# A router's logits as extra columns of attention's matmuls

## The edit

The centred router weights (8 columns) are multiplied by the transposed output projection once, at the start of the first expert stage, and put behind the columns of `wo`; the weights themselves are put behind the columns of `wv`. So the values' matmul, whose input is the normalised row, yields 8 columns that, times the row's standard deviation (`keep`) and plus a bias, are the residual's share of the logits, and the output projection yields the share of attention. The addition that makes x2 adds them too. The transposes of x2, the router's matmuls and their copies go away. In VectorE's and ScalarE's slots `heads` stands further ahead: on VectorE ahead of `low_queries` and `turned`, on ScalarE ahead of `keys_by_token`. The diff, cut to its core:

```diff
+            dve.wait_ge(centred, 1)
+            ch.link(nc.vector.tensor_copy(c["w_hi"]["v"][:, :, D:], wgc[:, :, 0:E]))
+            split_low(nc, c["w_lo"]["v"][:, :, D:], wgc[:, :, 0:E], c["w_hi"]["v"][:, :, D:])
...
+                act.wait_ge(wo_rated, 1)
+                nc.scalar.copy(c["w_hi"]["o"][:, :, D:], rated(ps_up[1])).then_inc(wo_hi, 1)
...
+                dve.wait_ge(wo_turned, 1)
+                nc.vector.tensor_copy(wo_t[:].rearrange("p j d -> p (j d)"), ps_up[1][:]).then_inc(wo_t_ready, 1)
...
+                dve.wait_ge(wo_hi, 1)
+                split_low(nc, c["w_lo"]["o"][:, :, D:], rated(ps_up[1]), c["w_hi"]["o"][:, :, D:]).then_inc(wo_lo, 1)
...
+                pe.wait_ge(next_in, 16 * len(w_next))
+                for j in range(KD):
+                    for k in range(KD):
+                        last = nc.tensor.transpose(ps_up[1][:, (j * KD + k) * P:(j * KD + k + 1) * P],
+                                                   next_raw[3][:, k, j * P:(j + 1) * P], c["ident"][:])
+                last.then_inc(wo_turned, 1)
+                pe.wait_ge(wo_t_ready, 1)
+                for k in range(KD):
+                    for j in range(KD):
+                        last = nc.tensor.matmul(ps_up[1][:, k * E:(k + 1) * E], wo_t[:, j, k * P:(k + 1) * P],
+                                                c["wgc"][:, j, 0:E], start=(j == 0), stop=(j == KD - 1),
+                                                skip_group_check=True)
+                last.then_inc(wo_rated, 1)
             pe.wait_ge(normed, 1)
...
-        xb, xr, x2 = (several(2, n, [P, TPB, D]) for n in ("xb", "xr", "x2"))
+        xb = several(2, "xb", [P, TPB, D])
+        xr, x2 = (several(2, n, [P, TPB, D + E]) for n in ("xr", "x2"))
+        keep = several(2, "keep", [P, TPB])
...
-            def rows3(b, half):
-                act.wait_ge(t3_done, 2 * b + half + 2)
-                nc.scalar.copy(xt3[:, :, half * 2 * P:(half + 1) * 2 * P],
-                               ps_t[:].rearrange("p k t i -> p k (t i)")).then_inc(xt3_ready, 1)
-
-            def by_expert(b):
-                act.wait_ge(lt_done, b + 2)
-                nc.scalar.copy(lt[:], ps_r[:, D:D + P]).then_inc(lt_ready, 1)
-
-            def logits_out(b):
-                act.wait_ge(lg_done, b + 2)
-                nc.scalar.copy(c["logits"][:, b + 1, :].rearrange("p (t e) -> p t e", e=E),
-                               of_experts(ps_r[:, D:D + P])).then_inc(lg_ready, 1)
+
...
                 scores(q, j % 2)
+                if not first:
+                    heads(q - 1, (j - 1) % 2)
                 keys_by_token(q + 1, (j + 1) % NV)
-                if t < 2 and not first:
-                    rows3(b - 1, t)
                 if t >= 2:
                     turned(b + 2, s, t - 2)
-                if t == 3:
-                    logits_out(b - 1)
-                if not first:
-                    heads(q - 1, (j - 1) % 2)
-                if t == 2:
-                    by_expert(b - 1)
                 if t in (1, 2):
                     keys(b + 1, 1 - s, t - 1)
                 if t in (0, 2):
                     normalised(b + 2, s, t // 2)
 
-            act.wait_ge(b_in, 16 * 4)
+            act.wait_ge(b_in, 16 * 5)
             root(0)
...
-            def values(q, v):
+            def values(q, v, s, t):
+
                 dve.wait_ge(v_done, q + 1)
+                nc.vector.scalar_tensor_tensor(xr[s][:, t, D:], ps_w[0][:, D:D + E], keep[s][:, t:t + 1], lg_bias[:],
+                                               ALU.mult, ALU.add)
...
-                nc.vector.tensor_tensor(x2[s][:, t, :], ps_r[:, 0:D], xr[s][:, t, :], ALU.add).then_inc(x2_ready, 1)
+                nc.vector.tensor_tensor(x2[s][:, t, :], ps_r[:, 0:D + E], xr[s][:, t, :], ALU.add).then_inc(x2_ready, 1)
                 dve.wait_ge(x2_ready, q + 2)
-                ch.link(nc.vector.bn_stats(stats3[:], x2[s][:, t, :]))
+                ch.link(nc.vector.bn_stats(stats3[:], x2[s][:, t, 0:D]))
                 step_past(dve, c["passed"])
                 last = nc.vector.bn_aggr(mv3b[:, t, :], stats3[:])
                 if t == TPB - 1:
                     ch.link(last)
                     ch.link(nc.vector.tensor_copy(mv3[:, bass.ds(TPB * b, TPB), :], mv3b[:]))
...
             def slot(ch, r, j, first=False):
                 q, b, s, t = place(r, j)
+                nxt = (j + 1) // TPB % 2
                 scores(q, j % 2)
+                if t == 3:
+                    ch.link(nc.vector.tensor_copy(keep[s][:], sd2[:]))
+                if j <= NR - 1 and not first:
+                    running_state(r, j - 1)
+                if not first:
+                    heads(q - 1, (j - 1) % 2)
                 if t in (1, 2):
                     low_queries(b + 1, 1 - s, t - 1)
-                if j <= NR - 1 and not first:
-                    running_state(r, j - 1)
                 if t >= 2:
                     turned(b + 2, s, t - 2)
-                if not first:
-                    heads(q - 1, (j - 1) % 2)
-                values(q + 1, (j + 1) % NV)
+                values(q + 1, (j + 1) % NV, nxt, (j + 1) % TPB)
                 if t == 0:
                     roots_in(ch, b + 2)
                 if t in (0, 1):
...
+            ch.link(nc.vector.tensor_copy(keep[1][:], sd2[:]))
+            dve.wait_ge(b_in, 16 * 5)
+            for k in range(KD):
+                last = nc.vector.tensor_scalar(bo_w[:, k, :], c["wgc"][:, k, 0:E], bo_c[:, k:k + 1], None, ALU.mult)
+            last.then_inc(bo_rated, 1)
             for k in range(KD):
...
+            dve.wait_ge(bias_done, 1)
+            nc.vector.tensor_copy(lg_bias[:], ps_r[:, D:D + E]).then_inc(bias_taken, 1)
...
-                    last = three(nc, ps_w[0][:, 0:D], xth[s][:, k, pos], xtl[s][:, k, pos],
+                    last = three(nc, ps_w[0][:, 0:D + E], xth[s][:, k, pos], xtl[s][:, k, pos],
...
-                    last = three(nc, ps_r[:, 0:D], oth[p][:, k, :], otl[p][:, k, :],
+                    last = three(nc, ps_r[:, 0:D + E], oth[p][:, k, :], otl[p][:, k, :],
...
-                if t < 2 and not first:
-                    if t == 0:
-                        pe.wait_ge(xtl_ready, 2 * b + 4)
-                    else:
-                        pe.wait_ge(xt3_ready, 2 * b + 1)
-                    turn_rows3(b - 1, 1 - s, t)
-                if first:
-                    pe.wait_ge(xtl_ready, 4)
-                if t == 2:
-                    pe.wait_ge(xt3_ready, 2 * b + 2)
-                    turn_rows(b + 2, 0)
-                if t == 3:
-                    pe.wait_ge(xtl_ready, 2 * b + 5)
-                    turn_rows(b + 2, 1)
-                    pe.wait_ge(kd_ready, q + 2)
-                    nc.tensor.transpose(ps_r[:, D:D + P], lt[:], c["ident"][:]).then_inc(lg_done, 1)
-
-                if t == 2:
-                    pe.wait_ge(kd_ready, q + 2)
-                    logits_by_expert(nc, c["wgc"], ps_r[:, D:D + P], xt3).then_inc(lt_done, 1)
+                if t == 0:
+                    pe.wait_ge(xtl_ready, 2 * b + 4)
+                if t >= 2:
+                    pe.wait_ge(xtl_ready, 2 * b + 2 + t)
+                    turn_rows(b + 2, t - 2)
 
                 pe.wait_ge(ss_dve, 2 * q + 1)
                 values(nxt, (j + 1) % TPB)
@@ -1383,10 +1393,6 @@
                     pe.wait_ge(ss_act, 2 * q + 2)
...
-                    if t == 2:
-                        pe.wait_ge(lt_ready, b + 1)
-                    if t == 3:
-                        pe.wait_ge(lg_ready, b + 1)
...
+                last = nc.tensor.matmul(ps_r[:, D:D + E], all_ones[:], bo_w[:, k, :], start=(k == 0), stop=(k == KD - 1))
+            last.then_inc(bias_done, 1)
...
-            pe.wait_ge(xt3_ready, 2 * NB + 1)
-            turn_rows3(NB - 1, 1, 1)
-            pe.wait_ge(xt3_ready, 2 * NB + 2)
-            logits_by_expert(nc, c["wgc"], ps_r[:, D:D + P], xt3).then_inc(lt_done, 1)
-            pe.wait_ge(lt_ready, NB + 1)
-            nc.tensor.transpose(ps_r[:, D:D + P], lt[:], c["ident"][:]).then_inc(lg_done, 1)
...
-            "w_hi": {n: sb(f"w{n}h", [P, KD, D], F32R) for n in "qkvo"},
-            "w_lo": {n: sb(f"w{n}l", [P, KD, D], F32R) for n in "qkvo"},
+            "w_hi": {n: sb(f"w{n}h", [P, KD, D + (E if n in "vo" else 0)], F32R) for n in "qkvo"},
+            "w_lo": {n: sb(f"w{n}l", [P, KD, D + (E if n in "vo" else 0)], F32R) for n in "qkvo"},
```

More of the change, by code:

```diff
@@ L597, in moe @@
         next_in, next_hi = sem("next_in"), sem("next_hi")
+        wo_turned, wo_t_ready, wo_rated, wo_hi, wo_lo = (sem(n) for n in ("wo_turned", "wo_t_ready", "wo_rated", "wo_hi", "wo_lo"))
+        wo_t = sb("wo_t", [P, KD, D]) if w_next else None
+        rated = lambda bank: bank[:, 0:KD * E].rearrange("p (k e) -> p k e", e=E)
         block = ctx.enter_context(nc.Block())
@@ L641, in _ @@
                 pool.wait_ge(next_hi, n + 1)
```

(64 more changed lines are left out.)

## The program it belongs to

```python
def _layernorm(x, axis=-1, eps=1e-05):
    m = jnp.mean(x, axis=axis, keepdims=True)
    v = jnp.var(x, axis=axis, keepdims=True)
    return (x - m) / jnp.sqrt(v + eps)
...
    # attention: x is (8, 1024, 256), 16 heads of 16
    q = (x @ Wq.T + bq).reshape(B, L, H, hd).transpose(0, 2, 1, 3)      # k, v alike
    scores = jnp.einsum('bhqd,bhkd->bhqk', q, k)
    scores = scores * causal[None, None] * decay                        # decay = gamma ** position of the query
    out = jnp.einsum('bhqk,bhkd->bhqd', scores, v)
    return out.transpose(0, 2, 1, 3).reshape(B, L, D) @ Wo.T + bo
...
    # experts: 8 of 256 -> 1024 -> 256, top two of each token
    logits = tokens.astype(jnp.float32) @ wg.astype(jnp.float32)
    gates = jax.nn.softmax(logits, axis=-1)
    idx1 = jnp.argmax(gates, axis=-1)
    logits_no1 = jnp.where(mask1 > 0, -jnp.inf, logits)
    idx2 = jnp.argmax(logits_no1, axis=-1)
    ...
    h = jax.nn.gelu(jnp.einsum('ecd,edf->ecf', disp, w_gate), approximate=False)
    eo = jnp.einsum('ecf,efd->ecd', h, w_down).reshape(Ee * C, Dd)
...
x = x + 0.5 * _L0_ffn_ref(_layernorm(x), wg, w_gate, w_down)
x = x + _L0_attn_ref(_layernorm(x), Wq, bq, Wk, bk, Wv, bv, Wo, bo, gamma)
x = x + 0.5 * _L0_ffn_ref(_layernorm(x), wg, w_gate, w_down)
```

## Where the time went without the edit

| what | value |
|---|---|
| time, median of 3 runs | 2246.93 us |
| the profiled execution's own time | 2245.46 us |
| its span | 2243.7 us |
| TensorE matmuls busy | 2033.0 us (91%) |
| VectorE busy | 1449.3 us (65%) |
| ScalarE busy | 852.2 us (38%) |
| GpSimd busy | 1211.2 us (54%) |

### One profiled run, no edit

One profiled execution on the slowest core, in us unless ns is written; L12 is line 12 of the kernel. 1 busy time (PEld: TensorE's weight loads), 2 busy tenths in 40 slices (PEclk: granted clock), 3 DMA queues, 4 the chain that ended last, 5 costly groups with the idle time before them and its releaser, 6 DMA issues. The chain is left out here.

```text
span 2243.7 us, 46108 instructions
## 1 busy us (share of the span) xinstructions
PE 2033.0 (91%) x17713; PEld 1774.2 (79%) x17715; DVE 1449.3 (65%) x3107; ACT 852.2 (38%) x1685; POOL 1211.2 (54%) x1057
## 2 busy tenths in 40 slices
PE   5469999999999997599999998379999999999996
PEld 4259999998999986477777776268999989999896
DVE  6846665666656665587877877946565665656655
ACT  4423332333323333455555554423332333323332
POOL 5176666666666666355555555154444544445444
PEclk9779999999999999799999999789999999999998
DMA  7722342333423333222222222422332423324233
GB/s 257 140 71 47 82 82 47 81 47 82 83 47 81 47 81 47 62 77 77 77 77 77 77 77 77 41 77 48 79 81 47 85 47 80 80 47 85 47 80 43
DMA packets 142698, 166.47 MB, mean 74 GB/s; under 512 B 32625, under 2 KB 129137, under 8 KB 142449
## 3 DMA queue, kind: packets, MB, share of 16 engines
q0 software_dynamic: 54272, 70.08, 19.3%
q1 hardware_dynamic: 87360, 84.55, 13.4%
q10 hardware_dynamic: 976, 10.50, 1.4%
HBM read 114.36 MB, written 61.21 MB: 78 GB/s over the span
## 5 line engine op out<-in xcount | busy, mean ns | idle before, releaser
L669 ACT ACTIVATE f_gelu<-f_ps_up 128x512 f32<-128x512 f32 x514 | 307.1, 598 | 974.2 <-PE f_ps_up L72 974.2
L714 DVE CAST f_gh<-f_gelu 128x512 fp32r<-128x512 f32 x514 | 242.6, 472 | 570.0 <-ACT f_gelu L669 566.8
L70 PE MATMUL f_ps_out<-f_wdh,f_gh 128*128 128x256 f32 x2048 | 575.1, 281 | 4.5 <-DVE f_gl L65 4.4
L71 PE MATMUL f_ps_out<-f_wdh,f_gl 128*128 128x256 f32 x2048 | 572.4, 280 | 0.0
L72 PE MATMUL f_ps_out<-f_wdl,f_gh 128*128 128x256 f32 x2048 | 571.0, 279 | 0.0
L70 PE MATMUL f_ps_up<-f_xh,f_wgh 128*128 128x512 f32 x1028 | 413.1, 402 | 5.6 <-DVE f_xl L65 5.6
L70 PEld LDWEIGHTS f_ps_out<-f_wdh,f_gh 128*128 128x128 f32 x2048 | 385.8, 188 | 34.5 <-DVE f_gl L65 12.4
L72 PE MATMUL f_ps_up<-f_xl,f_wgh 128*128 128x512 f32 x1028 | 407.8, 397 | 0.0
L71 PE MATMUL f_ps_up<-f_xh,f_wgl 128*128 128x512 f32 x1028 | 407.8, 397 | 0.0
L71 PEld LDWEIGHTS f_ps_out<-f_wdh,f_gl 128*128 128x128 f32 x2048 | 385.0, 188 | 22.9
L72 PEld LDWEIGHTS f_ps_out<-f_wdl,f_gh 128*128 128x128 f32 x2048 | 385.4, 188 | 0.0
(11 more groups left out here) (232 smaller groups left out, 3168.1 us busy)
## 6 DMA issues: line engine op xcount, KB each, us to landing
f_wg_raw<-in_w_gate SPq DMA_DIRECT2D x18, 1024.0 KB, 5.0
f_wd_raw<-in_w_down SPq DMA_DIRECT2D x18, 1024.0 KB, 8.3
a_xb<-after_moe SPq DMA_DIRECT2D x20, 512.0 KB, 3.9
a_xr<-after_moe SPq DMA_DIRECT2D x18, 512.0 KB, 6.4
r_x<-in_x SPq DMA_DIRECT2D x16, 512.0 KB, 8.9
out_rows<-a_x SPq DMA_DIRECT2D x16, 512.0 KB, 4.0
dispatch_rows<-a_x SPq DMA_DIRECT2D x16, 512.0 KB, 5.7
f_xg<-in_x,f_idx_row POOLq DMA_INDIRECT x128, 2.8
```

Of the source, the lines that this page charges most:

```text
L70: nc.tensor.matmul(out, ah, bh, start=first, stop=False)
L71: nc.tensor.matmul(out, al, bh, start=False, stop=False)
L669: nc.scalar.activation(g[s][:], ps_up[s][:], ACT.Gelu).then_inc(g_ready, 1)
L714: nc.vector.tensor_copy(gh[s][:], g[s][:]).then_inc(gh_ready, 1)
```

## Expected

TensorE was taken to bound attention, VectorE close behind. Half of some 45 us of relief kept (23 us), 4 us off the stage's end and 5 us added at starts gave about 22 us less: 2225 us, range 2208 to 2240.

## On the chip

The edit saved 1.0% of the run time.

The changed kernel takes 2224.6 us (median of 4 runs, 2221.98 to 2225.54) against 2246.59 us for the kernel before beside it (4 runs, 2245.53 to 2247.21): ratio 0.990, 95% interval 0.9888 to 0.9912, 22 us less.

A forecast was written before the change was run, and what follows sets the result against it.

The forecast's parts named there:

- TensorE the tightest engine, VectorE close behind: Attention's steady part: TensorE recorded busy for 396.6 of 420 us, so the tightest; VectorE for 338.0, close behind.
- Some 45 us of relief on TensorE: Attention: work and waits taken off TensorE by removing the router's work and evacuating the heads earlier, some 45 us.
- half of it kept, 23 us: Attention: half of TensorE's 45 us of relief was taken to show in the time, 23 us.
- 25 us of work: TensorE in attention: turns of x2, router matmuls and a last transpose removed, about 1.7 us a block, 25 us.
- 3.9 of waits of the router: Attention: the router's weight loads no longer wait for ScalarE's copy, 3.9 us.
- 19.7 ahead of the output projection: Attention: with heads evacuated earlier, the output projection's weight loads, idle 19.7 us, should find their operand ready.
- 3 us of extra columns: TensorE in attention: eight more columns in each of 12 matmuls a slot add about 3 us in all.
- the low queries, which now stand directly ahead of the values: VectorE's slot: the added work fits only if this order still suits TensorE, whose next scores wait for the values.
- About 20 us of added work on VectorE: Attention: one more small operation a slot and two small copies a block, about 20 us, fitting into 82 us idle.
- The ends: End of attention loses its last turn, router and transposes, 4 us; starts of first expert stage and attention gain 5 us.
- The way to the other side: VectorE limits slots with low queries; its additions and the new serial starts land whole, 2258 us; chance of slower 0.06.

## Review

### Why the prediction was right

**The main cause.** The kernel fell from 2246.59 to 2224.6 us because two holds on attention's loop went together: the heads were evacuated late, so that TensorE idled ahead of the output projection, and TensorE carried the router's transposes and matmuls. Moving the heads alone took the kernel from 2246.05 to 2235.58 us (10.5 us), putting the router into extra columns alone took it to 2242.6 us (3.5 us), both together 22 us. The parts do not add, by about 8 us, and the profiles show what each left in the way: with the columns alone TensorE's weight loads waited 37 us for the low part of the heads, where 19.7 us stood before; with the heads moved alone TensorE was busy for 400 of 420 us and had little room left. The early heads also shortened VectorE's work, from 368.1 us over 15 blocks with the columns alone to 353.7 with both, since fewer of its operations ran into GpSimd's; how much of the 8 us that is was not measured.

**TensorE the tightest engine, VectorE close behind: right, and decisive.** After the change both hold the loop. Adding 17 us of small operations to VectorE made the changed kernel 13 us slower; giving 24 us of transposes and router matmuls back to TensorE made it 11.5 us slower. An engine that set every slot would have returned its whole addition, and the other none.

**Some 45 us of relief on TensorE, half of it kept, 23 us: right in direction, and the size in part luck.** The steady loop gave 21.97 us (28.52 to 27.06 us a block). The terms named were 25 us of work, 3.9 of waits of the router and 19.7 ahead of the output projection; they add up to 48.6, and to 45.6 only with the 3 us of extra columns taken off. The half was a judgement and had no row behind it, so that 23 us hit the loop's gain is luck. By terms it went otherwise. For the work, 25 us less 3 were counted; over the same 15 blocks TensorE's recorded busy time fell from 403.0 to 373.7 us, 29.3 us, a rough figure, since with only the heads moved, and the same matmuls, it already fell by 5.8. The wait ahead of the output projection was sized too high: 19.7 us is the idle time of the weight loads, that of the matmuls was 13.1 us, and moving the heads alone gave 10.5 us. And TensorE's idle time as a whole did not fall but rose, from 24.8 to 32.2 us, as other waits took that one's place. The relief was also treated as one sum, as if its parts were independent, and that the runs do not bear out: alone they give 14 of the 22 us.

**What was not kept.** The prediction named the low queries, which now stand directly ahead of the values for which the next scores wait. The changed kernel shows that wait, 28.5 us on the weight loads of the scores, in a list where it had not been, and with only the heads moved it is there too, 14.7 us. But taking the low queries out of its way does not pay: with them moved behind the values the wait fell from 28.5 to 4.1 us, and the kernel became 5 us slower, 2229.32 us, as the wait for the low heads came back. These two places were compared; whether another order of VectorE's slot is better stays open.

**About 20 us of added work on VectorE: the size was near, and another effect moved the sum.** The new operation is 13.1 us and its two copies some 5 us. VectorE's busy time rose by 26 us in a window of 420 us, but that window holds more blocks than before; over the same 15 blocks it rose by 11.5 us, from 342.2 to 353.7. The scale-and-shift of four columns (128x4 elements) rose from 3.1 to 12.6 us in the window of 420 us: it used to start 0.2 us ahead of the end of a masking operation of GpSimd, and now starts 0.8 us ahead of it. The low queries fell from 1530 to 1342 ns apiece at the mean (1762 to 1556 ns at the median), since more of them run clear of GpSimd. Neither was foreseen. The Trainium skill, "SBUF — State Buffer", section "Who interferes with whom", states that a VectorE instruction with two SBUF inputs contends with a GpSimd instruction that reads SBUF, and calls the port pair that they share an exclusive lock. By that rule the low queries and the scale-and-shift are exposed and the values' addition, one of whose inputs is in PSUM, is not; the trace agrees: 737 to 1798 ns, 161 to 844 ns, and 405 to 416 ns. It also looks like a full block: each scale-and-shift that starts during a masking operation ends 15 to 26 ns after that operation.

**The ends: two terms mis-sized, which cancelled.** The prediction took 4 us off the end of attention and put 5 us on the starts. Measured were 0.55 us less at the end and 1.6 us more up to the start of attention, with next to nothing between that start and the first store (65.42 and 65.26 us). At the end there was little to gain: ScalarE's last root, behind its copies of logits, began 2.75 us after the last store of x2 (1398.07 and 1395.32 us) and now begins 1.74 us after it (1376.54 and 1374.80); at the start, the new folding of the router's weights ran while TensorE waited for the gathered rows, 18.6 us of idle time in the kernel before, and the first transposes of rows began 0.2 us later. Even the 1.6 us is not safely of the change: the kernel with only the heads moved, which lacks the folding, reached attention at 903.15 us, and the one with the columns alone, which has it, at 902.18.

**The way to the other side**, VectorE becoming the limit and its additions landing whole on the path, came true in part: when the new operation was issued three times instead of once, 13 of the 17 us added landed in the time. It did not turn the time: even with the heads left late, the kernel with the columns and all of VectorE's additions was 3.5 us faster than before.

### What to carry to other kernels

In a loop where two engines hand over to each other several times in a slot, work removed from one may show in the time only as far as the other's next handover comes earlier too (here the columns gave 3.5 us with the heads late, and 11 us on top of the moved heads): price the removal together with the order of the evacuations, and look at the wait that will stand last. Compare busy times over the same number of blocks, not over the same number of microseconds. After such a change, add a known amount to each engine in turn; the share that comes back says how much of the loop each one holds. Read the least and the median duration of an instruction, not only the mean: a wide gap can mean that a neighbour stretches it, and then the mean will move when the order does.

### What the runs showed of the hardware

A VectorE instruction may take several times as long by what GpSimd runs beside it. The low queries (128x512, both tensors in SBUF) take 737 ns at the least, 1556 ns at the median in the changed kernel, and 743 ns at the median when GpSimd's masking is left out; an operation on 128x4 elements takes 161 ns or 830 ns. The starts and ends say that VectorE waits for the whole of GpSimd's operation: in the kernel without masking 17 low queries of the steady loop took more than 900 ns, each of them started during an operation of GpSimd, and the longest, 2543 ns, started 0.40 us into an addition of 128x1024 elements that took 2.39 us and ended 0.55 us after it. Two tensors in SBUF are not needed for it: the copy of four columns, which reads one, takes 158 ns at the median in the changed kernel and 1075 ns without the masking, where each of its 16 copies starts during GpSimd's low keys and ends 24 to 28 ns after them.

The small operation on 8 columns takes 214 ns apiece, the same kind of operation on 512 columns 737 ns, so by an estimate from these two nearly all of its cost is fixed, while eight more columns on a matmul of 256 changed the mean of the values' matmuls by 1 to 5 ns.
